# Later mean passes of a graph kernel: cell sums in two column halves, other numbers of blocks and gathered groups

### What does this kernel compute?

```python
def _sage_conv(x, src, dst, ea, Wl, bl, Wr):
    msg = jax.nn.relu(x[src] + ea)
    s = jax.ops.segment_sum(msg, dst, num_segments=N)
    cnt = jax.ops.segment_sum(jnp.ones((msg.shape[0],), msg.dtype), dst, num_segments=N)
    agg = s / jnp.maximum(cnt, 1.0)[:, None]
    return agg @ Wl + bl + x @ Wr
...
ea = edge_attr @ emb_ea
x = jax.nn.relu(_sage_conv(x, src, dst, ea, Wl0, bl0, Wr0))
x = jax.nn.relu(_sage_conv(x, src, dst, ea, Wl1, bl1, Wr1))
x = _sage_conv(x, src, dst, ea, Wl2, bl2, Wr2)
```

### What was edited?

Only the two later mean passes get other work; the first has one column half and its old order. A cell's sum matmul now writes partitions 0 to 63 of the PSUM bank for even cells and 64 to 127 for odd cells, with the same stationary and moving shapes as before. DVE adds each block in two additions, the upper half first. There are 43 blocks instead of 38, and 59 plain groups instead of 79; 58 of them are spread over the blocks (one or two each), one follows the last block. The order of the additions into `accT` is listed when the kernel is built.

```diff
 BLOADS = 16 * (1 + len(QUADS))
-SAGE_BLOCKS, SAGE_GROUPS = 38, 2
...
 
-        def sage_pass(name, table, nodes, B, per, first_pass=False):
+        def sage_pass(name, table, nodes, B, spares, first_pass=False):
 
             g0, n1 = GB * B, NG - GB * B
+            beside = n1 - spares
+            begin = [beside * b // B for b in range(B + 1)] + [n1]
+
+            def groups_of(b):
+
+                return begin[b + 1] - begin[b]
             width = D + 1 if first_pass else D
             attr_ring = attr_first if first_pass else attr_later
             AR = len(attr_ring)
             ea_banks = [bank[0]] if first_pass else [bank[0], bank[1]]
-            at_plain = [5] if first_pass else [2, 8]
+            at_plain = [[], [5], [2, 8]]
             at_sums = 8
             flush = [0, 3, 7, 12] if first_pass else [3, 7, 12]
             add_at = 2 if first_pass else 4
             plain_after = 0 if first_pass else 1
             at_bin = [1, 4, 7, 10]
             at_aux = [2, 4, 6, 9, 11]
-            assert len(at_plain) == per and 0 < n1 - per * B and (per == 1 or not first_pass) and (n1 - per * B == 1 or not first_pass)
-            spares = n1 - per * B
+            assert spares > 0 and max(map(groups_of, range(B))) < len(at_plain)
+            assert not first_pass or spares == 1 and begin[:B + 1] == list(range(B + 1))
             pieces = NPC * B
             cellf = [c.rearrange("p (k w) -> p k w", w=PW) for c in cells]
...
             JR, SR = len(joint), len(sums)
+            HALVES = 1 if first_pass else 2
+
+            def half_sums(u, half):
+
+                return sums[u % SR][half * D:half * D + width, 0:MW]
+
             plain_sum = bank[6][0:width, 0:WIN]
             aux_sum = bank[7][D:P, 0:WIN]
             rank_sum = bank[0][:, G * D:G * D + TS]
             stored = bins[0:NBK * SL * TS, :].rearrange("(b p t) w -> b p (t w)", p=SL, t=TS)
 
-            def acc_of(b, j):
-
-                return (per + 1) * b + j - (max(0, b - B) if isinstance(b, int) else 0)
-
-            def spare_spot(k):
-
-                return (*after(B - 1, (B - 1) % UB, (B - 1) // UB, 1 + k // per), k % per)
+            def due_at(b, i):
+
+                return [begin[b] + j for j, at in enumerate(at_plain[groups_of(b)]) if at == i]
+
+            added = []
+            for b in range(B):
+                for i in range(NPC):
+                    if i == add_at and b:
+                        added.append(("block", b - 1))
+                    if first_pass and i == at_sums + 1:
+                        added.append(("group", b))
+                    if not first_pass:
+                        added += [("group", n - 1) for n in due_at(b, i - plain_after) if n]
+            if not first_pass:
+                added.append(("group", beside - 1))
+            added.append(("block", B - 1))
+            added += [("group", n) for n in range(beside, n1)]
+            before = {event: k for k, event in enumerate(added)}
+            assert len(before) == len(added) == n1 + B
 
             def spot(b, u, it, i, n):
...
-                    def gather(b, u, it, j):
-                        n = per * b + j
-                        s, lap = laps(per, u, it, j, RR)
+                    def gather(n):
+                        s = n % RR
...
                     def body(b, u, it):
-                        for j in range(per):
-                            gather(b, u, it, j)
+                        for n in range(begin[b], begin[b + 1]):
+                            gather(n)
...
 
                         qn, k = NPC * b + i, NPC * u + i
                         wait(pe, (q["cells_ready"], qn + 1), (q["far_hot_ready"], qn + 1),
-                             *([(q["accumulated"], (per + 1) * (b - SR + 1))] if i == 0 else []))
+                             *([(q["accumulated"], before["block", b - SR] + 1)] if i == 0 and b >= SR else []))
                         for c in range(PC):
-                            last = nc.tensor.matmul(sums[u % SR][0:width, 0:MW], cellf[k % RR][0:SL, c, 0:width],
+                            last = nc.tensor.matmul(half_sums(u, c % HALVES), cellf[k % RR][0:SL, c, 0:width],
                                                     far_hot[k % RR][0:SL, c * MW:(c + 1) * MW],
-                                                    start=i == 0 and c == 0, stop=i == NPC - 1 and c == PC - 1)
+                                                    start=i == 0 and c < HALVES, stop=i == NPC - 1 and c >= PC - HALVES)
                         last.then_inc(q["cells_summed"].handle, 1)
...
+                    def plain_sums(n):
+                        s = n % RR
                         wait(pe, (q["msg_ready"], n + 1), (q["sel_ready"], n + 1),
-                             (q["accumulated"], acc_of(b, j) - (1 if j == 0 and not (isinstance(b, int) and b > B) else 0)))
+                             *([(q["accumulated"], before["group", n - 1] + 1)] if n else []))
                         for c in range(G):
                             last = nc.tensor.matmul(plain_sum, msg[s % R][:, c, 0:width], sel[s % R][:, c, :],
                                                     start=c == 0, stop=c == G - 1)
                         last.then_inc(q["sum_ready"].handle, 1)
...
+                    def plain_event(n):
+                        plain_ea(n)
+                        if n and not first_pass:
+                            plain_sums(n - 1)
...
                         w = accT[0:width, ds(base, MW)]
-                        wait(ve, (q["cells_summed"], NPC * (b + 1)), (q["accumulated"], (per + 1) * (b + 1) - 1))
-                        nc.vector.tensor_tensor(w, w, sums[u % SR][0:width, 0:MW], ALU.add).then_inc(q["accumulated"].handle, 1)
-
-                    def plain_add(b, u, it, j):
-                        n = per * b + j
-                        s, lap = laps(per, u, it, j, RR)
...
                         w = accT[0:width, ds(base, WIN)]
-                        wait(ve, (q["sum_ready"], n + 1), (q["accumulated"], acc_of(b, j)))
+                        wait(ve, (q["sum_ready"], n + 1), (q["accumulated"], before["group", n]))
                         nc.vector.tensor_tensor(w, w, plain_sum, ALU.add).then_inc(q["accumulated"].handle, 1)
 
-                    def plain_event(b, u, it, j):
-                        plain_add(b, u, it, j)
-                        if j:
-                            plain_accumulate(b, u, it, j - 1)
-                        elif not (first_pass or isinstance(b, int) and b == 0):
-                            plain_accumulate(*after(b, u, it, -1), per - 1)
+                    def plain_event(n):
+                        plain_add(n)
+                        if n and not first_pass:
+                            plain_accumulate(n - 1)
 
                     LINKS = 6 + 3 + 3
 
...
 
         sage_pass("sage0", A["x"], X_parts, NBK, 1, True)
         sage_dense(0)
-        sage_pass("sage1", node_table, Y_parts, SAGE_BLOCKS, SAGE_GROUPS)
+        sage_pass("sage1", node_table, Y_parts, SAGE_BLOCKS, 1)
         sage_dense(1)
-        sage_pass("sage2", node_table, Y_parts, SAGE_BLOCKS, SAGE_GROUPS)
+        sage_pass("sage2", node_table, Y_parts, SAGE_BLOCKS, 1)
         sage_dense(2)
         gin_pass("gin0", node_table, X)
```

More of the change, by code:

```diff
@@ L48 @@
 BLOADS = 16 * (1 + len(QUADS))
-SAGE_BLOCKS, SAGE_GROUPS = 38, 2
+SAGE_BLOCKS = 43
 SLW = P
@@ L55 @@
 assert N * 2521 < 1 << 24 and all(n * 2521 >> 17 == n // TS for n in range(N))
-assert NG - GB * NBK == NBK + 1 and 0 <= NG - (GB + SAGE_GROUPS) * SAGE_BLOCKS < GB
+assert NG - GB * NBK == NBK + 1
 assert SAGE_BLOCKS <= NBK
@@ L307, in build @@
                  "spread", "near_ready", "fetched", "joined", "cells_ready", "far_hot_ready", "weighed", "turned_ready", "adj_ready",
-                 "adj_out_ready", "cells_summed", "accumulated", "auxsel_ready",
+                 "adj_out_ready", "cells_summed", "half_added", "accumulated", "auxsel_ready",
                  "rows_free", "ea_ready", "sum_ready", "aux_ready", "sel_ready", "pre_ready", "msg_ready", "acc_done",
@@ L825, in _, with plain_loads @@
                 def _(sp):
-                    def plain_loads(b, u, it, j):
-                        n = per * b + j
-                        a, lap = laps(per, u, it, j, AR)
+                    def plain_loads(n):
+                        a = n % AR
                         wait(sp, (q["ea_ready"], n - AR + 1))
@@ L843, in aux_load @@
                     def aux_load(b, u, it, j):
-                        g = (GB + per) * b + j
-                        s, lap = laps(GB + per, u, it, j, R)
+                        g = (GB + 1) * b + j
+                        s, lap = laps(GB + 1, u, it, j, R)
                         wait(sp, (q["aux_ready"], g - R + 1))
@@ L878, in body @@
                                     aux_load(b, u, it, at_aux.index(i))
```

(105 more changed lines are left out.)

### Where does the old version spend its time?

One profiled execution on the slowest core, in us unless ns is written; L12 is line 12 of the kernel. 1 busy time (PEld: TensorE's weight loads), 2 busy tenths in 40 slices (PEclk: granted clock), 3 DMA queues, 4 the chain that ended last, 5 costly groups with the idle time before them and its releaser, 6 DMA issues. The chain is left out here.

```text
span 12527.1 us, 243468 instructions
## 1 busy us (share of the span) xinstructions
PE 9412.7 (75%) x80887; PEld 8311.0 (66%) x80888; DVE 7796.0 (62%) x22927; ACT 4394.5 (35%) x9638; POOL 8186.1 (65%) x8293
## 2 busy tenths in 40 slices
PE   5888888888999978888566666766666675666665
PEld 4777777776878868887465555545565554565554
DVE  6777777777767750102666666666666675666667
ACT  2455455453333310000333333333333333333332
POOL 5666666645777755352577777667777757777774
PEclk9888888888999989898555555555555555555555
DMA  4656666654666657685233333233333323333332
GB/s 142 185 181 185 186 182 188 184 173 135 198 171 196 197 182 266 215 267 173 71 96 96 95 96 96 75 84 95 96 96 96 95 67 93 96 96 96 95 96 55
DMA packets 1245761, 1718.96 MB, mean 137 GB/s; under 512 B 235528, under 2 KB 976003, under 8 KB 1244266
## 3 DMA queue, kind: packets, MB, share of 16 engines
q1 hardware_dynamic: 597034, 703.33, 17.7%
q10 hardware_dynamic: 384064, 707.19, 17.6%
q0 software_dynamic: 263424, 292.78, 11.6%
HBM read 1345.17 MB, written 357.22 MB: 136 GB/s over the span
## 5 line engine op out<-in xcount | busy, mean ns | idle before, releaser
L2030 POOL DMA_INDIRECT rows<-gat_table,wgt x2457 | 2330.1, 948 | 962.1 <-issue 747.9
L2030 POOL DMA_INDIRECT Y<-gat_table,wgt x2394 | 2270.6, 948 | 729.5 <-issue 729.5
L913 POOL DMA_INDIRECT bins<-scratch,slots x1288 | 1312.3, 1019 | 959.4 <-issue 675.1
L981 PE MATMUL bank<-xT 112*64 112x120 f32 (+1 forms) x12688 | 1476.3, 278 | 0.0
L925 POOL DMA_INDIRECT rows<-node_table,listed x1106 | 1216.2, 1100 | 338.7 <-issue 337.8
L2043 PE MATMUL scores<-ident,rep 128*128 128x128 f32 x2436 | 610.7, 428 | 1075.9 <-ACT rep L2126 1075.9
L981 PEld LDWEIGHTS bank<-xT 112*64 112x64 f32 (+1 forms) x12688 | 1405.9, 145 | 11.7
L2043 PE MATMUL scores<-ident,scratch 128*128 128x128 f32 x2415 | 605.7, 429 | 1027.5 <-ACT scratch L2126 1027.5
L2084 PE MATMUL bank<-sel,msg 128*72 128x32 f32 x9702 | 1308.6, 309 | 0.0
L1268 ACT ACTIVATE xT<-xT 112x256 f32<-112x256 f32 x1586 | 657.3, 414 | 1771.9 <-DVE xT L1108 1454.8
L2084 PEld LDWEIGHTS bank<-sel,msg 128*72 128x72 f32 x9702 | 1215.7, 237 | 44.5
(11 more groups left out here) (264 smaller groups left out, 19118.8 us busy)
## 6 DMA issues: line engine op xcount, KB each, us to landing
work<-in_dst_rows SPq DMA_DIRECT2D x693, 448.0 KB
xT<-bins ACTq DMA_DIRECT2D x1586, 119.0 KB
adj<-work ACTq DMA_DIRECT2D x598, 240.0 KB
work<-adj ACTq DMA_DIRECT2D x184, 780.0 KB
xT<-adj ACTq DMA_DIRECT2D x184, 780.0 KB
work<-near_table SPq DMA_DIRECT2D x988, 128.0 KB
near_table<-work SPq DMA_DIRECT2D x598, 128.0 KB
bins<-zeros ACTq DMA_DIRECT2D x46, 1547.0 KB
```

The source lines that it names most:

```text
L913: nc.gpsimd.indirect_dma_start(bins, bass.IndirectOffsetOnAxis(slots[u % 2][:, r * G + j:r * G + j + 1], 0), binf[r][:, j, :], None).then_ ...
L981: last = nc.tensor.matmul(sums[u % SR][0:width, 0:MW], cellf[k % RR][0:SL, c, 0:width], far_hot[k % RR][0:SL, c * MW:(c + 1) * MW], start= ...
L2030: nc.gpsimd.indirect_dma_start(rows[s][:, j, :], None, gat_table, bass.IndirectOffsetOnAxis(edge_sources[:, g * G + j:g * G + j + 1], 0)). ...
```

### What were the times without the change?

| | us |
|---|---|
| time, median of 3 runs | 12556.71 (12555.8 to 12557.42) |
| span of the profiled execution | 12527.1 |
| PE busy | 9412.7 (75%) |
| PEld busy | 8311.0 (66%) |
| DVE busy | 7796.0 (62%) |
| ACT busy | 4394.5 (35%) |
| POOL busy | 8186.1 (65%) |
| the stretch 3900 to 4500 us, in the third mean pass: PE busy | 599.99 of 600 |
| the same stretch: POOL busy | 470.77 of 600 |

### Faster or slower?

Faster: a run takes 2.3% less time than it did.

| | before | after |
|---|---|---|
| time, median (us) | 12557.06 (12555.8 to 12560.87, 4 runs) | 12267.58 (12265.39 to 12279.62, 4 runs) |
| ratio, 95% interval | | 0.9772 [0.9761, 0.9784] |
| span of the profiled execution | 12527.1 | 12277.8 |

The account below looks back on a forecast made before the run. TensorE was taken as the bound, GpSimd nearly level. Per pass 38 x 19.35 = 735 us become 43 x 15.1 = 649 us, plus 13 us at the end: 99 us, twice 198 us, giving 12360 us, range 12260 to 12620.

Parts of the forecast that it names:

- GpSimd nearly level: Later mean passes before the change: 426 gathers take 472.3 us plus 129.8 us of issue in a 600 us stretch.
- its 413 gathers: GpSimd per later mean pass: gathers fall from 553 to 413, needing 582 us, below the time of 43 blocks.
- TensorE's sum: TensorE's block before: 104 cell records 11.1 us, 156 fetch records 4.5 us, two groups 3.7 us, filling 19.35 us.
- 1.35 groups: Plain gathered groups per block after the change, in place of two: 2.5 us of TensorE's block.
- the case that the halves run one after the other: Cell matmuls gain nothing: block 18.1 us, 43 of them 778 us, total 12617 us; slower overall given chance 0.17.
- 64 to 84 ns a cell record, near 71: Cell matmuls writing alternate column halves: time per record falls from 107 ns, so cells take 7.4 us of a block.
- the 0.7 us of new waits: TensorE's block after the change: allowance for new waits on top of cells, fetches and groups.
- DVE just below, at 13.4: DVE's block: 13.9 us loses an estimated 0.8 us of group work, gains a 0.27 us addition, staying below TensorE's 15.1.
- the 13 us forecast for the pass's end: End of each later mean pass: the 9 us wait for gathered rows and two trailing groups (4 us) go.
- the milder loss: TensorE in the later mean passes: being less filled, it gets a lower granted clock; no size given.

### Why was the prediction right in direction, and which terms were off?

**What made it faster.** Main cause: cell matmuls that write partitions 0 to 63, in turn with those that write 64 to 127, cost half. A flush of 32 cell records took 1.79 us instead of 3.43. With all cells in one half and everything else as changed, the kernel took 12647.1 us, against 12267.58 with both halves: 380 us. Two halves are also two PSUM addresses written in turn, and no run separates the two, as none used two sums in the same half. The attributes' f32 matmul speaks against the addresses: it takes 0.93 us for two records of 448 columns, 1.04 ns a column, no less than the 0.89 ns (107 / 120) of the cells in one half, although it comes back to an address only after 448 columns. The second part of the change, 20 fewer gathered groups per pass, is worth nothing alone (with one half the new division is 92 us slower than before) and is needed all the same: with both halves but the old 38 blocks and 79 groups the kernel took 12540.23 us against 12554.92, since GpSimd's 553 gathers at about 1.4 us fill the pass and DVE waits for rows. Halves alone give some 15 us, division alone a loss of 92 us, both together 289 us.

**The bound before.** The prediction named TensorE, busy 300 of 300 us, with GpSimd nearly level, and that was right: with the halves but the old division of work, GpSimd's gathers were the limit. That its 413 gathers would fit into the shorter pass was right too: after, they even wait a little for DVE (4.2 us of 400).

**The length of a block of before was mis-sized.** The prediction divided 600 us by 31 additions, 19.35 us. The first and the last of the third pass's 38 additions lie 733.5 us apart, 37 intervals, so 19.82 us. That is 0.47 x 38 = 18 us per pass that the prediction did not see as there to be gained. It also hid a shortfall in TensorE's sum: with one half and 1.35 groups a block took 19.0 us, where the prediction's terms gave 18.1. So the time it named for the case that the halves run one after the other, 12617 us, was 30 us too low; such a kernel took 12647.1 us.

**The pace of the cell records: wrong.** The prediction expected 64 to 84 ns a cell record, near 71. No run shows these terms for even and odd cells: their records start 51 ns apart, and their loads 48 ns ((1.63 - 0.14) / 31 in the flush of 32), closer together than the 64 ns a load of the plain groups (14 loads of 64 columns in 0.89 us, after as before). The cells cost 5.8 us of a block (two flushes of 1.8 us, one of 2.2), not 7.4. At 48 ns from start to start, loads of 137 ns each overlap one another and the matmuls. Whether the loads or the matmuls set the 51 ns is not shown. Nor does a run show the 0.7 us of new waits as such: what came in its place stands in the next paragraph.

**What fills the block now.** The prediction put TensorE at 15.1 us and DVE just below, at 13.4. Measured is 14.7 us, with DVE busy 375.01 of 400 us (13.8 us of a block), TensorE 375.35, and the DMA engines 0.92 of the time. That 15.1 came so near is in part luck. The cells were forecast 1.6 us too dear. For all that comes on top of cells, fetches and groups the forecast had 0.7 us, and 1.9 us were measured (14.7 less 5.8, 4.5 and 2.5): 0.9 us in which TensorE stood idle, the rest inside its busy time. With the one-hot of the destinations built for only 60 of 120 columns, each of 13 pieces costs DVE 0.25 us less; that freed 3.2 us of DVE and only 0.4 us of the block. Loading only half of each source one-hot as well freed another 0.55 us, and then TensorE was busy 394 of 400 us at 13.7 us a block. So TensorE's own work fills all but about 1 us of the block, and DVE and the loads share what is left; which of these two comes first is not shown. The smaller block makes 0.4 x 43 = 17 us per pass beyond the forecast.

**The sum.** 38 x 19.82 = 753 us become 43 x 14.7 = 632 us, and with the 13 us forecast for the pass's end (the wait of 8.9 us for rows and two trailing groups) that is 134 us. In the traces the second pass is 781.5 - 635.9 = 146 us shorter and the third 783 - 652 = 131 us. The prediction had 99 us per pass, and so 198 us in all where the two passes gave 277 us. The measured 12267.58 us lies only 8 us above the lower bound of its range, 12260. The two profiled executions differ by 249 us only, since in the one of after the second pass starts 6.5 us later and the part behind the third pass lasts 20.6 us longer (8020.2 us against 7999.6), though no code differs there. In the other six traces of kernels with this part unchanged it takes 8008 to 8025 us, so it is the profiled execution of before that was short, and that one was itself 30 us below its median. Of the 289 us between the medians 12 us are left that the two passes do not show.

**The granted clock** stayed at 1.00 in mid-pass (0.99 or 1.00 in the third pass from 3900 us on before and after), with TensorE busy 94% of the time, so the milder loss that the prediction named, a lower granted clock for a less filled TensorE, did not come. It did come with both halves and the old division of work: TensorE, waiting in between, was busy 82% of the 600 us from 3800 to 4400, and the granted clock was 0.91.

**How far apart the halves may be in the order.** With even and odd cells the half changes every two records. In runs of four records a half (two cells low, two high) the pace nearly stayed (1.84 us for 32 records, against 1.79) and the kernel took 12277.57 us; in runs of eight (the half changes with the piece of four cells) a record cost 71 to 85 ns, and the kernel took 12382.19 us. Why runs of four keep the pace, at 53 to 57 ns, and runs of eight lose part of it is not shown; the measurement decides on the price.

### What carries over to other kernels?

With stationaries of 64 columns, two sums in the two partition halves of one bank halved the cost of the matmuls here (51 ns a record against 104 to 107) for one more small addition (0.28 us); that nearly held when the half changed every four records (53 to 57 ns). The gain showed only when the engine that was nearly level, here GpSimd with its gathers, got less work in the same change (289 us, against 15 with the old division): compare all engines' need per block before and after, and move work until they meet. Count intervals, not events, when a period is read from a trace.

### What was not expected of the hardware?

Two halves written in turn cost half of one: 51 ns a record from start to start, against 104 to 107 in one half, for loads of 112 x 64 and 120 moving columns in f32. That nearly holds in runs of four records (53 ns from start to start), but only in part in runs of eight (71 to 85 ns). The faster pass asks more of DMA: the 16 engines move 254 GB/s and are busy 0.92 of the time, and TensorE waits for loads 7.6 + 2.0, some 10 us in 400:

```profile
L985 PE MATMUL scores<-work 128*128 128x64 bf16 x2808 | 111.0, 193 | 11.3 <-DMA work<-near_table 7.6 <-DVE xT L1122 3.1 <-issue 0.4
L985 PE MATMUL bank<-work 128*128 128x64 bf16 x1404 | 60.8, 194 | 3.5 <-DMA work<-near_table 2.0 <-issue 1.0 <-DVE xT L1122 0.4
```
